# One core, audio-tower kernel: states in blocks of four batches, first kernel rows loaded by GpSimd, y stored by SyncE between its loads

## The chip, the cores and the metric

The program runs on one core of one Trainium2 chip. The metric is the device time of one launch in microseconds (us). The core has TensorE (PE; PEld is its weight load), VectorE (DVE), ScalarE (ACT), GpSimd (POOL) and SyncE (SP, which only issues transfers). SBUF is the on-chip memory of 128 partitions, PSUM the memory that TensorE writes into, DRAM the memory outside. All DMA transfers run on the core's 16 DMA engines.

## The reference

The input x is 128 batches of 125 time steps with 256 channels. Cut to what matters:

```python
h = tok(x)                                    # a causal filter of 32 taps along time, then (s @ Wv.T) @ Wo.T + biases; 126 steps out
h = h + ssm(layernorm(h))                     # per channel: a long convolution along time with a kernel K[channel, :], plus D * x
h = h + ffn(layernorm(h))                     # mixture of experts: a router chooses 2 of 8 experts per token

def ssm(x):                                   # batch, time, channel
    y = irfft(rfft(K, n) * rfft(x, n), n)[..., :L]     # L = 126 steps
    return y + x * D

def ffn(x):
    h = relu(relu(x @ rW1 + rb1) @ rW2 + rb2)           # rW1 256x1024, rW2 1024x1024
    scales = softmax(h @ rW3 + rb3); top 2; capacity 19 tokens per expert and batch
    ...                                                 # two matmul layers per expert, weighted sum
```

## The kernel before

There are four phases, each a block of five instruction streams (one per engine). A block ends in a barrier that all engines reach before any goes on.

**Tokens** (`phase_tokens`). 16 turns of 4 pairs of batches. In a turn PE does the filter (`ps_s<-conv,x_in`) of turn i and the projection (`ps_h`) of turn i-1: for each pair one bias matmul (L595, `sel` times `bias`, which takes 64 rows of the contraction) and 12 matmuls of 256 columns (L86 to L88). ACT rounds the filtered values (`s_hi`, L416), copies the projected ones to `xn` in SBUF (L425) and normalises them in place in `xn` (L406). DVE makes `s_lo` (L527), takes the layernorm statistics (L535 to L545) and gives ACT `shift` and `rstd`. SP loads x, and stores the projected values (before they are normalised) to `h_scratch` in DRAM (L274). POOL computes the convolution kernels K, stores them to `kern_scratch` in DRAM (L376) and then has nothing to do. After the last turns SP waits for that store and loads the first 64 channels' kernel rows to `rows_in` in 8 slots (`load_hankel`, L123), two of them before its last four stores and six behind them.

**States** (`phase_states`). The convolution of one channel is one matmul: a 126x126 Toeplitz matrix (stationary) times `xn[:, :, h]`, 128 batches at one channel (moving). 256 channels are 4 turns of 64; a turn is 16 units of 4 channels (one PSUM bank per unit, 8 banks), and 8 slots of 2 units. For each slot SP loads kernel rows (504 KB, runs of 512 B), DVE reverses them into `toep` (L657), PE does 8 channels (L673), ACT copies each unit's PSUM bank back over `xn` (L687), so that y takes the place of the normalised input. There is one `toep` and one `rows_in`, so a slot is copied when PE has done its last turn's, and loaded again when it has been copied. After two turns ACT itself issues the stores of the first 128 channels of y to DRAM:

```python
            for n in range(4):
                b = slice(n * B // 4, (n + 1) * B // 4)
                act.dma_start(y_dram[:, b, 0:P], xn[:, b, 0:P]).then_inc(y_stored, 16)
```

**Router** (`phase_router`). 32 groups of 4 batches. `xn` lies where the router's own tiles will be, so at the start SP stores the other 128 channels of y in six pieces (`store_left`, L881), and each engine waits for the pieces (`left_gone`) under the tiles that it writes first. Behind the first two pieces SP loads group 0 of y (L887); DVE adds it to `c_h` (L1090), takes statistics, ACT normalises, PE transposes (L1258). ACT rounds router weight W1 to `w1_hi` (L1068), PE runs layer 1 of group 0 (L86 to L88, 48 matmuls). W2 (`raw_w`, 4 MB) is loaded by SP behind all of y's pieces (L896); ACT rounds it in 8 pieces (L1064), DVE and POOL make `w_lo` (L849), and PE waits for the last of them before layer 2 of group 0. From then on the loop over groups runs.

**Experts** (`phase_experts`) is not touched.

Buffers: `y_dram` is (time, batch, channel); y of one batch and time step is 256 channels side by side, so a store of 128 channels moves runs of 512 B.

Of the kernel before, what the change touches and what calls it, by code (L numbers as in the profile page):

```python
# [13 lines left out]
P = 128  # L14
# [19 lines left out]
LPAD = 256  # L34

# [83 lines left out]
def load_hankel(eng, scratch, hankel, i, s):  # L119

    n = HANKEL // HANKEL_SLOTS
    rows = bass.AP(scratch["kern"].tensor, (i * HANKEL + s * n) * LPAD, [[1, T], [LPAD, n], [1, P]])
    eng.dma_start(hankel["rows"][:, s * n:(s + 1) * n, :], rows).then_inc(hankel["loaded"][s], 16)  # L123


def phase_tokens(nc, A, scratch, xn, hankel):
# [3 lines left out]
    with ExitStack() as ctx:  # L130
# [24 lines left out]
        sel_f32 = sb("sel_f32", [2 * PART, T])  # L155
        sel = sb("sel", [2 * PART, T], F32R)
        bias = sb("bias", [2 * PART, 2, C], F32R)
# [7 lines left out]
        h1 = xn  # L165
# [89 lines left out]
        def _(sp):  # L255
# [36 lines left out]
        def _(pool):  # L292
# [79 lines left out]
            for c in range(CC):  # L372
# [4 lines left out]
                           kern[:, :, P - T:2 * P]).then_inc(kern_out, 16)  # L377

        @block.scalar
        def _(act):  # L380
# [19 lines left out]
            def normalise(i, k):  # L400
                if k == 0:
                    wait_apart(act, norm_ready, i + 1, passed_act)
                for j in range(2):
                    n = 2 * k + j
                    b = xn[:, bass.ds(2 * (i * STEP + k) + j, 1), :].rearrange("p o c -> p (o c)")
                    act.activation(b, b, ACT.Identity, bias=shift[:, n:n + 1], scale=rstd[:, n:n + 1])\  # L406
                       .then_inc(norm_done, 1)
# [34 lines left out]
        def _(dve):  # L442
# [17 lines left out]
            for j in range(2):  # L460
                ch.step(dve.tensor_copy(bias[:, j], ps_b[0:2 * PART, 0:C]))
# [149 lines left out]
def phase_states(nc, A, scratch, xn, hankel, raw1):  # L611
# [9 lines left out]
    y_dram, rows_in, toep_loaded = scratch["y"], hankel["rows"], hankel["loaded"]  # L621
    with ExitStack() as ctx:
# [5 lines left out]
        y_stored = ctx.enter_context(nc.semaphore("y_stored"))  # L628
# [5 lines left out]
        def _(sp):  # L634
            def turn(i):
# [6 lines left out]
            with sp.Fori(1, TURNS_B) as i:  # L642
                turn(i)
            sp.dma_start(raw1[:], A["L0_ffn_rW1"].rearrange("(k p) n -> p k n", p=P)).then_inc(raw_in, 16)
# [1166 lines left out]
```

## Time and profile before

| | |
|---|---|
| median of 3 runs | 3249.26 us (3242.13 to 3254.14) |
| the profiled execution | 3242.92 us, its span 3241.1 us, mean granted TensorE clock 0.979 |
| busy share of the span | PE 96%, PEld 80%, DVE 62%, ACT 32%, POOL 37% |
| DMA | 203.40 MB, mean 63 GB/s |
| tokens phase | from 0 to about 252 us |
| states phase | about 252 to 383.5 us |
| router phase to the start of its layer 2 of group 0 | 383.5 to 441.7 us |

The profile takes one execution. The span is the time from its first to its last instruction; 1.8 us of the execution lie around it. PE's share is high over the whole, but not in every stage, and a row of 10 us or of one stage tells more than the mean. Matmul records overlap: PE's pace is the distance between the starts of two of them, and where rows are merged it is the duration divided by the count.

### The profile page before, as it was taken

How to read it: one execution, taken by the hardware profiler on the slowest of the kernel's cores; microseconds unless marked ns; L12 is line 12 of the kernel's file. 1: busy time of each engine (PE TensorE's matmuls, PEld its weight loads, DVE VectorE, ACT ScalarE, POOL GpSimd, SP SyncE). 2: the span in 40 equal slices, each digit the busy share in tenths (PEclk: the TensorE clock that was granted, in tenths of full speed). 3: DMA queues.
4: the chain of work that ended last, by engine and by line, in shares of the span. 5: the costliest groups of instructions: out<-in, count | busy, mean ns of one | idle time of the engine just before them, and what ended most of it. 6: DMA issues, size and time to landing. Idle time of an engine off the chain costs nothing. (4 is left out here: it accounts for less than half of the span.)

```text
span 3241.1 us, 49605 instructions
## 1 busy us (share of the span) xinstructions
PE 3097.3 (96%) x16147; PEld 2584.5 (80%) x16147; DVE 2008.5 (62%) x4337; ACT 1046.5 (32%) x1932; POOL 1190.8 (37%) x1018
## 2 busy tenths in 40 slices
PE   7898579999999999999999999999979999999998
PEld 6777558888888888888888888888758888888887
DVE  6872145556556556556556555565477788778875
ACT  3563223233233332332332332332233233333332
POOL 3920022222222222222222222222246677667755
PEclk9998789999999999999999999999979999999999
DMA  4459541121111211211211211211213323332232
GB/s 124 144 152 232 148 144 29 28 56 28 36 48 28 42 42 28 56 28 28 56 28 28 56 28 28 56 28 34 74 43 83 81 39 70 85 81 55 52 58 31
DMA packets 235840, 203.40 MB, mean 63 GB/s; under 512 B 84194, under 2 KB 214196, under 8 KB 233700
## 3 DMA queue, kind: packets, MB, share of 16 engines
q1 hardware_dynamic: 195830, 173.58, 19.6%
q0 software_dynamic: 21968, 20.19, 5.4%
q10 hardware_dynamic: 17950, 8.46, 0.9%
q8 instruction: 51, 0.84, 0.1%
q14 instruction: 41, 0.34, 0.0%
HBM read 110.05 MB, written 92.14 MB: 62 GB/s over the span
## 5 line engine op out<-in xcount | busy, mean ns | idle before, releaser
L86 PE MATMUL ps_m<-a_hi,w_hi 128*128 128x504 f32 x2048 | 807.4, 394 | 20.3 <-DVE w_lo L849 20.3
L88 PE MATMUL ps_m<-a_hi,w_lo 128*128 128x504 f32 x2048 | 796.0, 389 | 0.0
L87 PE MATMUL ps_m<-a_lo,w_hi 128*128 128x504 f32 x2048 | 795.8, 389 | 0.0
L1002 ACT ACTIVATE relu<-ps_m,rb 128x504 f32<-128x504 f32 x512 | 349.2, 682 | 1221.6 <-PE ps_m L88 1221.6
L971 POOL CAST a_part<-a_rest 128x504 bf16<-128x504 f32 x256 | 182.5, 713 | 1401.9 <-DVE a_rest L1127 1401.9
L86 PEld LDWEIGHTS ps_m<-a_hi,w_hi 128*128 128x128 f32 x2048 | 385.4, 188 | 98.4 <-DVE w_lo L849 20.7
L88 PEld LDWEIGHTS ps_m<-a_hi,w_lo 128*128 128x128 f32 x2048 | 385.1, 188 | 80.1
L87 PEld LDWEIGHTS ps_m<-a_lo,w_hi 128*128 128x128 f32 x2048 | 385.6, 188 | 75.1
L1124 DVE CAST a_part<-relu 128x504 bf16<-128x504 f32 x256 | 108.3, 423 | 533.0 <-ACT relu L1002 531.4
L1733 PE MATMUL ps_o<-d_w,d_a_hi 128*128 128x512 f32 x1216 | 429.0, 397 | 0.0
L1630 ACT ACTIVATE d_relu<-ps_d,d_b 128x512 f32<-128x512 f32 (+1 forms) x320 | 208.3, 666 | 555.9 <-PE ps_d L88 531.2
L1735 PE MATMUL ps_o<-d_w,d_a_lo 128*128 128x256 f32 x1216 | 341.2, 281 | 0.0
L1648 DVE TENSOR_TENSOR d_a_lo<-d_relu,d_a_hi 128x512 fp32r<-128x512 f32 (+1 forms) x320 | 323.5, 1011 | 11.0
L973 POOL TENSOR_TENSOR a_part<-a_rest,a_part 128x504 bf16<-128x504 f32 x256 | 310.6, 1213 | 20.5
L1733 PEld LDWEIGHTS ps_o<-d_w,d_a_hi 128*128 128x128 f32 x1216 | 228.2, 188 | 54.5
L1646 DVE CAST d_a_hi<-d_relu 128x512 fp32r<-128x512 f32 (+1 forms) x320 | 229.5, 717 | 60.0 <-ACT d_relu L1630 58.8
L86 PE MATMUL ps_d<-d_x_hi,d_w_hi 128*128 128x512 f32 (+1 forms) x640 | 244.9, 383 | 6.6 <-DVE d_x_lo L1689 3.1
L88 PE MATMUL ps_d<-d_x_hi,d_w_lo 128*128 128x512 f32 (+1 forms) x640 | 243.5, 380 | 0.7 <-issue 0.7
L87 PE MATMUL ps_d<-d_x_lo,d_w_hi 128*128 128x512 f32 (+1 forms) x640 | 243.4, 380 | 0.0
L1735 PEld LDWEIGHTS ps_o<-d_w,d_a_lo 128*128 128x128 f32 x1216 | 229.7, 189 | 1.2
L86 PE MATMUL ps_m<-xT_hi,w_hi 128*128 128x504 f32 x512 | 203.5, 397 | 2.5 <-DVE xT_lo L1106 2.5
L1119 DVE TENSOR_TENSOR a_lo<-relu,a_hi 128x504 fp32r<-128x504 f32 x256 | 200.2, 782 | 8.8
(262 smaller groups left out, 4608.0 us busy)
## 6 DMA issues: line engine op xcount, KB each, us to landing
rows_scratch<-rows SPq DMA_DIRECT2D x32, 608.0 KB, 7.3
d_rows<-rows_scratch SPq DMA_DIRECT2D x7, 2432.0 KB, 8.7
w_raw<-in_L_ffn_eW SPq DMA_DIRECT2D x16, 1024.0 KB, 11.7
h_scratch<-xn SPq DMA_DIRECT2D x64, 252.0 KB
rows_in<-kern_scratch SPq DMA_DIRECT2D x32, 504.0 KB
c_h<-h_scratch SPq DMA_DIRECT2D x32, 504.0 KB
c_y<-y_scratch SPq DMA_DIRECT2D x32, 504.0 KB
result<-c_h SPq DMA_DIRECT2D x32, 504.0 KB
```

The lines of the kernel that those rows point to most:

```text
L86: pe.matmul(out, w_hi, x_hi, start=start, stop=False)
L87: pe.matmul(out, w_hi, x_lo, start=False, stop=False)
L88: return pe.matmul(out, w_lo, x_hi, start=False, stop=stop)
L971: pool.tensor_copy(a2_part[1][:, t], rest).then_inc(a2_mid_ready, 1)
L973: pool.tensor_tensor(a2_part[2][:, t], rest, a2_part[1][:, t], ALU.subtract).then_inc(a2_low_ready, 1)
L1002: act.activation(relu[:, t % RELU], ps_m[t % MM][:, 0:GT], ACT.Relu, bias=bias[:, t:t + 1]).then_inc(relu_done, 1)
L1119: dve.tensor_tensor(a1_lo[:, t], relu[:, t % RELU], a1_hi[:, t].bitcast(F32), ALU.subtract)\
L1630: act.activation(relu[:, t % RELU, 0:n], ps_m[t % MM][:, 0:n], ACT.Relu, bias=b1[:, bass.ds(e * HC + t, 1)]).then_inc(relu_done, 1)
L1646: dve.tensor_copy(a_hi[s][:, t, 0:n], relu[:, t % RELU, 0:n]).then_inc(hi_ready, 1)
L1648: dve.tensor_tensor(a_lo[s][:, t, 0:n], relu[:, t % RELU, 0:n], a_hi[s][:, t, 0:n].bitcast(F32), ALU.subtract).then_inc(lo_ready, 1)
L1733: pe.matmul(ps_o[r][:, 0:2 * C], a_hi[s][:, k, rows_at], w2[q][:, k].rearrange("p h c -> p (h c)"), start=(k == 0), stop=(k == HC - 1))
L1735: last = pe.matmul(ps_o[r][:, 0:C], a_lo[s][:, k, rows_at], w2_hi[q][:, k], start=False, stop=(k == HC - 1), skip_group_check=True)
```

## The change

It has these parts, of which none changes the arithmetic.

1. **Layout.** The normalised input, and y, now lie as (time, block of 4 batches, channel, 4 batches), in SBUF and in `y_dram`. So ACT's normalise writes its 256 channels 16 B apart; PE's moving operand in the states phase is 32 pieces of 4 neighbouring values where it was 128 single values 1 KB apart; a store of 64 channels moves runs of 1 KB, a load of group 0 of y one run of 4 KB per partition, and DVE's add reads y 16 B apart. `xn` is one block longer: the projected values `h1` lie one block further on than the normalised ones, and ACT waits once per turn for its own earlier activations (`norm_done`).
2. **Bias matmul.** `sel` and `bias` have 126 rows, the added ones zero in `sel`.
3. **First kernel rows.** POOL loads all 8 slots right after its store of the kernels; SP does not.
4. **Stores of y.** ACT issues none. SP issues, turn by turn, the loads of the next 8 slots and then four stores of the turn's 64 channels; at the end W2's 8 loads, and the first 32 of the last 64 channels. 32 channels (`Y_LEFT`) are left to the router phase in place of 128. W1 is loaded behind the first 8 slots.

Cut to its core:

```diff
+BLK = 4
+Y_LEFT = 32
-        sel = sb("sel", [2 * PART, T], F32R)
-        bias = sb("bias", [2 * PART, 2, C], F32R)
+        sel = sb("sel", [T, T], F32R)
+        bias = sb("bias", [T, 2, C], F32R)
-        h1 = xn
+        normed = xn[:, 0:B * C].rearrange("p (k c b) -> p k c b", c=C, b=BLK)
+        h1 = xn[:, BLK * C:(B + BLK) * C].rearrange("p (b c) -> p b c", c=C)
...
-            sp.wait_ge(kern_out, 16)
-            for s in range(2):
-                load_hankel(sp, scratch, hankel, 0, s)
             turn(TURNS, load=False)
-            for s in range(2, HANKEL_SLOTS):
-                load_hankel(sp, scratch, hankel, 0, s)
...
+            pool.wait_ge(kern_out, 16)
+            for s in range(HANKEL_SLOTS):
+                load_hankel(pool, scratch, hankel["rows"], hankel["first_in"][s // 4], 0, s)
...
+                if k % 2 == 0 and k:
+                    wait_apart(act, norm_done, 2 * (i * STEP + k), passed_act)
-                    act.activation(b, b, ACT.Identity, bias=shift[:, n:n + 1], scale=rstd[:, n:n + 1])\
+                    to = normed[:, bass.ds(2 * i + n // BLK, 1), :, n % BLK].rearrange("p o c -> p (o c)")
+                    act.activation(to, b, ACT.Identity, bias=shift[:, n:n + 1], scale=rstd[:, n:n + 1])\
...
+            def store(c0, n, upto):
+                sp.wait_ge(y_ready, upto)
+                for k in range(0, B // BLK, 8):
+                    sp.dma_start(y_dram[:, k:k + 8, c0:c0 + n], x[:, k:k + 8, c0:c0 + n]).then_inc(y_stored, 16)
+
+            for i in range(1, TURNS_B):
                 for s in range(SLOTS):
-                    wait(sp, toep_ready, (i - 1) * SLOTS + s + 1)
-                    load_hankel(sp, scratch, hankel, i, s)
+                    sp.wait_ge(toep_ready, (i - 1) * SLOTS + s + 1)
+                    load_hankel(sp, scratch, rows_in, toep_loaded[s], i, s)
+                if i == 1:
+                    sp.dma_start(raw["w1"][:], A["L0_ffn_rW1"].rearrange("(k p) n -> p k n", p=P)).then_inc(raw_in, 16)
+                store((i - 1) * HANKEL, HANKEL, i * UNITS)
+            sp.wait_ge(toep_ready, TURNS_B * SLOTS)
+            for k in range(HC):
+                sp.dma_start(raw["w2"][:, k], A["L0_ffn_rW2"][k * P:(k + 1) * P]).then_inc(raw2_in[k], 16)
+            store((TURNS_B - 1) * HANKEL, C - Y_LEFT - (TURNS_B - 1) * HANKEL, TURNS_B * UNITS - Y_LEFT // CH)
             sp.wait_ge(raw_in, 16)
-            sp.wait_ge(y_stored, 64)
...
-                        last = pe.matmul(ps[n % BANKS][0:T, c, :], toep[:, n * CH + c, :], xn[:, :, bass.ds(h, 1)].rearrange("p b o -> p (b o)"),
+                        last = pe.matmul(ps[n % BANKS][0:T, c, :].rearrange("p (k b) -> p k b", b=BLK),
+                                         toep[:, n * CH + c, :],
+                                         x[:, :, bass.ds(h, 1), :].rearrange("p k o b -> p k (o b)"),
...
-            for n in range(4):
-                b = slice(n * B // 4, (n + 1) * B // 4)
-                act.dma_start(y_dram[:, b, 0:P], xn[:, b, 0:P]).then_inc(y_stored, 16)
...
-        LEFT = [slice(0, 4), slice(4, 16), slice(112, B), slice(16, 48), slice(48, 80), slice(80, 112)]
+        LEFT = [slice(0, 1), slice(1, 4), slice(28, 32), slice(4, 12), slice(12, 20), slice(20, 28)]
         def left_gone(eng, upto):
+            eng.wait_ge(y_stored, 16 * 16)
...
-            for k in range(HC):
-                sp.dma_start(raw["w2"][:, k], A["L0_ffn_rW2"][k * P:(k + 1) * P]).then_inc(raw2_in[k], 16)
...
-                dve.tensor_tensor(h2[:], h1[:], y[:], ALU.add).then_inc(h2_ready, 1)
+                dve.tensor_tensor(h2[:], h1[:], y[:].rearrange("p c b -> p b c"), ALU.add).then_inc(h2_ready, 1)
```

SP's stream from the last stores of the tokens phase to the start of the router phase, before (`h_scratch` are the projected values, `rows_in` a slot of kernel rows, `raw_w` first W1 and then W2, `c_h` and `c_y` group 0 of the projected values and of y):

```order
L274 DMA h_scratch<-xn 126x512 [waits h1_ready] x4
L123 DMA rows_in<-kern_scratch 126x8x128 [waits kern_out]
L123 DMA rows_in<-kern_scratch 126x8x128
L274 DMA h_scratch<-xn 126x512 [waits h1_ready] x4
L123 DMA rows_in<-kern_scratch 126x8x128 x6
...
L644 DMA raw_w<-in_L_ffn_rW 128x2x1024
L622 UNCONDITIONAL_BRANCH [waits y_stored,raw_in]
L862 UNCONDITIONAL_BRANCH [waits barrier_Pool_Activation_PE_DVE_SP_release]
L883 DMA c_h<-h_scratch 126x1024
```

The same stretch of SP's stream with the change:

```order
L277 DMA h_scratch<-xn 126x512 [waits h1_ready] x8
L132 UNCONDITIONAL_BRANCH [waits h1_stored2,h1_stored3,h1_stored1,h1_stored0]
L636 UNCONDITIONAL_BRANCH [waits barrier_Pool_Activation_PE_DVE_SP_release]
L125 DMA rows_in<-kern_scratch 126x8x128 [waits toep_ready] x8
L649 DMA raw_w<-in_L_ffn_rW 128x2x1024
L641 DMA y_scratch<-xn 126x8x256 [waits y_ready]
L641 DMA y_scratch<-xn 126x8x256 x3
...
L653 DMA raw_w<-in_L_ffn_rW 128x1024 [waits toep_ready]
L653 DMA raw_w<-in_L_ffn_rW 128x1024 x7
L641 DMA y_scratch<-xn 126x8x128 [waits y_ready]
L641 DMA y_scratch<-xn 126x8x128 x3
L626 UNCONDITIONAL_BRANCH [waits raw_in]
```

The eight first loads have left SP, and behind each turn's eight loads stand four stores of y (left out: the second and third such group), then the eight loads of W2 and four last stores; all of it is in front of the barrier.

The start of the router phase on SP before:

```order
L881 DMA y_scratch<-xn 126x4x128
L881 DMA y_scratch<-xn 126x12x128
L887 DMA c_y<-y_scratch 126x1024 [waits left_stored0]
L888 DMA raw<-in_L_ffn_rW 128x8x8
L890 DMA rb<-in_L_ffn_rb 128x8x1 x2
L892 DMA rb<-in_L_ffn_rb 128x8
L881 DMA y_scratch<-xn 126x16x128
L881 DMA y_scratch<-xn 126x32x128 x3
L896 DMA raw_w<-in_L_ffn_rW 128x1024 x8
```

And with the change:

```order
L890 DMA y_scratch<-xn 126x128
L890 DMA y_scratch<-xn 126x3x128
L896 DMA c_y<-y_scratch 126x1024 [waits left_stored0,y_stored]
L897 DMA raw<-in_L_ffn_rW 128x8x8
L899 DMA rb<-in_L_ffn_rb 128x8x1 x2
L901 DMA rb<-in_L_ffn_rb 128x8
L890 DMA y_scratch<-xn 126x4x128
L890 DMA y_scratch<-xn 126x8x128 x3
```

The pieces of y are a quarter as large, the load of y's group 0 also waits for all sixteen stores of the states phase, and W2's loads are gone from here. On POOL, behind its store of the kernels, stand the first loads:

```order
L373 DMA kern_scratch<-wo 128x2x254 [waits a_setup_pool]
L125 DMA rows_in<-kern_scratch 126x8x128 [waits kern_out]
L125 DMA rows_in<-kern_scratch 126x8x128 x7
L132 UNCONDITIONAL_BRANCH
```

Before, the branch to the barrier stood right behind the store there.

## Rows read from the trace of the kernel before

**Rows 1.** Busy time by stage: us, each engine, TensorE's granted clock, DMA share, GB/s
```profile
184.00:240.00 56.00, 54.66 (x382) 46.92 (x383) 39.28 (x157) 39.39 (x79) 0.96 (x1) 1.00 0.52 160
257.00:327.00 70.00, 70.00 (x320) 65.45 (x319) 17.01 (x26) 18.75 (x32) 0.00 (x0) 0.96 0.91 234
340.00:383.00 43.00, 42.41 (x192) 39.48 (x192) 2.74 (x4) 17.00 (x32) 0.00 (x0) 0.95 0.18 52
```

**Rows 2.** Waits from 240 to 450 us: who, for whom: us, times, longest
```profile
PE ps_x L1258 <- ACT c_x L987: 20.9, 1, 20.9
```

**Rows 3.** Timeline of PE and ACT: start, us, instruction, idle before
```profile
313.76 25.49 ACTq L695 DMA_DIRECT2D y_scratch<-xn  x4
340.40 42.41 PE L673 MATMUL ps_y<-xn,toep 126*126 x192 [13.28 <-ACT xn L687]
399.69 1.90 ACT L1068 CAST w_hi<-raw_w 128x2048 fp32r<-128x2048 f32 x1 [16.18 <-DMA y_scratch<-xn]
441.73 0.79 PE L86 MATMUL ps_m<-a_hi,w_hi 128*128 128x504 f32 x1 [20.28 <-DVE w_lo L849]
```

**Rows 4.** Timeline of DVE at the start of the states and router phases
```profile
255.96 3.65 DVE L657 COPY toep<-rows_in 126x1008 f32<-126x1008 f32 x6 [7.99 <-PEq L130]
393.86 1.22 DVE L1090 TENSOR_TENSOR c_h<-c_h,c_y 126x1024 f32<-126x1024 f32 x1 [38.27 <-DMA c_y<-y_scratch]
399.15 0.16 DVE L1100 SCALAR_TENSOR_TENSOR c_shift<-c_mv,c_rstd 126x4 f32<-126x4 f32 x1
```

**Rows 5.** Timelines of DVE and ACT: a tokens turn, and ACT's last turn
```profile
232.13 0.68 DVE L527 TENSOR_TENSOR s_lo<-ps_s,s_hi 128x504 fp32r<-128x504 f32 x1 [1.27 <-ACT s_hi L416]
248.09 4.04 ACT L406 ACTIVATE xn<-xn,shift,rstd 126x256 f32<-126x256 f32 x8 [2.60 <-DVE shift L545]
```

**Rows 6.** Timelines of SP and POOL: issues of transfers
```profile
384.18 0.91 SPq L881 DMA_DIRECT2D y_scratch<-xn  x2
388.98 0.33 SPq L887 DMA_DIRECT2D c_y<-y_scratch  x1
184.10 0.96 POOL L376 DMA_DIRECT2D kern_scratch<-wo  x1 [0.32 <-POOL wo L373]
```

**Rows 7.** Timeline of PE: the states phase and the filter of one turn
```profile
256.70 70.42 PE L673 MATMUL ps_y<-xn,toep 126*126 126x128 f32 x320 [15.75 <-DVE toep L657]
219.46 3.73 PE L586 MATMUL ps_s<-conv,x_in 125*128 125x126 f32 x32
```

**Rows 8.** DMA totals of 256:304, 243:246, 395:423 and 424:431 us
```profile
DMA packets 22308, 11.30 MB, mean 235 GB/s; under 512 B 309, under 2 KB 22306, under 8 KB 22306
DMA packets 605, 0.96 MB, mean 321 GB/s; under 512 B 55, under 2 KB 161, under 8 KB 605
DMA packets 14295, 7.86 MB, mean 281 GB/s; under 512 B 121, under 2 KB 14132, under 8 KB 14294
DMA packets 781, 2.83 MB, mean 404 GB/s; under 512 B 91, under 2 KB 91, under 8 KB 780
```

**Rows 9.** W2's roundings: ns min/median/max, first and last start
```profile
L1064 ACT CAST w_hi<-raw_w x8: 1042/1056/1069, 424.0 to 433.1; 128x1024 fp32r<-128x1024 f32 x8
L849 DVE TENSOR_TENSOR w_lo<-raw_w,w_hi x5: 1217/1218/1220, 435.9 to 440.5; 128x1024 fp32r<-128x1024 f32 x5
L849 POOL TENSOR_TENSOR w_lo<-raw_w,w_hi x3: 2346/2347/2516, 425.2 to 431.4; 128x1024 fp32r<-128x1024 f32 x3
```

**Rows 10.** Timeline of PE in a tokens turn, around one bias matmul
```profile
224.96 0.29 PE L88 MATMUL ps_h<-w_hi,s_lo 128*126 128x256 f32 x1
225.17 0.49 PE L595 MATMUL ps_h<-bias,sel 64*126 64x512 f32 x1
225.59 0.38 PE L86 MATMUL ps_h<-w_hi,s_hi 128*126 128x256 f32 x1
225.81 0.28 PE L87 MATMUL ps_h<-w_lo,s_hi 128*126 128x256 f32 x1
```

**Rows 11.** The page: TensorE's busy tenths in 40 slices of the span
```profile
PE   7898579999999999999999999999979999999998
```

More of the change, by code:

```diff
@@ L116, with load_hankel @@
 RSTD_STEPS = 2 + 3 * 3
-def load_hankel(eng, scratch, hankel, i, s):
+def load_hankel(eng, scratch, rows, loaded, i, s):
     n = HANKEL // HANKEL_SLOTS
-    rows = bass.AP(scratch["kern"].tensor, (i * HANKEL + s * n) * LPAD, [[1, T], [LPAD, n], [1, P]])
-    eng.dma_start(hankel["rows"][:, s * n:(s + 1) * n, :], rows).then_inc(hankel["loaded"][s], 16)
+    table = bass.AP(scratch["kern"].tensor, (i * HANKEL + s * n) * LPAD, [[1, T], [LPAD, n], [1, P]])
+    eng.dma_start(rows[:, s * n:(s + 1) * n, :], table).then_inc(loaded, 16)
 def phase_tokens(nc, A, scratch, xn, hankel):
@@ L460, in _ @@
             for j in range(2):
-                ch.step(dve.tensor_copy(bias[:, j], ps_b[0:2 * PART, 0:C]))
+                ch.step(dve.tensor_copy(bias[:, j], ps_b[0:T, 0:C]))
             for j in range(2):
@@ L620, in phase_states @@
     assert UNITS * CH == HANKEL and SLOTS == HANKEL_SLOTS
-    y_dram, rows_in, toep_loaded = scratch["y"], hankel["rows"], hankel["loaded"]
+    y_dram, rows_in, first_in, toep_loaded = scratch["y"], hankel["rows"], hankel["first_in"], hankel["loaded"]
+    x = xn[:, 0:B * C].rearrange("p (k c b) -> p k c b", c=C, b=BLK)
     with ExitStack() as ctx:
@@ L657, in turn @@
                     dve.tensor_copy(toep[:, h, :], rows_in[:, h, T - 1::-1]).then_inc(toep_ready, 1)
-            turn(0)
+            turn(0, first=True)
             with dve.Fori(1, TURNS_B) as i:
@@ L686, in turn, with phase_router @@
                     act.wait_ge(y_done, i * UNITS + n + 1)
-                    act.copy(xn[:, :, bass.ds(h, CH)], ps[n % BANKS][0:T].rearrange("p h b -> p b h")).then_inc(y_ready, 1)
+                    act.copy(x[:, :, bass.ds(h, CH), :],
+                             ps[n % BANKS][0:T].rearrange("p h (k b) -> p k h b", b=BLK)).then_inc(y_ready, 1)
             turn(0)
-            with act.Fori(1, TURNS_B // 2) as i:
+            with act.Fori(1, TURNS_B) as i:
                 turn(i)
-            act.wait_ge(y_ready, C // CH // 2)
-            for n in range(4):
-                b = slice(n * B // 4, (n + 1) * B // 4)
-                act.dma_start(y_dram[:, b, 0:P], xn[:, b, 0:P]).then_inc(y_stored, 16)
-            with act.Fori(TURNS_B // 2, TURNS_B) as i:
-                turn(i)
-def phase_router(nc, A, scratch, w, raw, y_left, result, d):
+def phase_router(nc, A, scratch, w, raw, raw2_in, y_left, y_stored, result, d):
     h1_dram, y_dram, rows_dram, meta_dram = scratch["h1"], scratch["y"], scratch["rows"], scratch["meta"]
@@ L819, in phase_router @@
         small_in = sem("small_in")
-        raw2_in = [sem(f"raw2_in{k}") for k in range(HC)]
         hi_done = sem("router_hi_done")
@@ L1766, in build @@
         far_space = ExitStack()
[L1767 to L1775 removed]
+        hankel = {"space": far_space, "first_in": [ctx.enter_context(nc.semaphore(f"first_in{n}")) for n in range(2)],
+                  "loaded": [ctx.enter_context(nc.semaphore(f"toep_loaded{n}")) for n in range(HANKEL_SLOTS)]}
+        raw2_in = [ctx.enter_context(nc.semaphore(f"raw2_in{k}")) for k in range(HC)]
+        y_stored = ctx.enter_context(nc.semaphore("y_stored"))
+        with nc.sbuf_tensor("xn", [T, (B + BLK) * C], F32) as xn:
+            phase_tokens(nc, A, scratch, xn, hankel)
+            far_space.close()
+            with nc.sbuf_tensor("raw_w2", [P, HC, HID], F32, side="right") as raw2:
+                with nc.sbuf_tensor("raw_w1", [P, CC, HID], F32, side="right") as raw1:
+                    raw = {"w1": raw1, "w2": raw2}
+                    phase_states(nc, A, scratch, xn, hankel, raw, raw2_in, y_stored)
+        y_left = xn[:, 0:B * C].rearrange("p (k c b) -> p k c b", c=C, b=BLK)
         w = {"place": sb("place", [T, GB * E]), "unchosen": sb("unchosen", [T, GB * E]),
```

40 lines of the change are left out of this document (15 added, 25 removed).

## The prediction

> **What bounds the kernel now.** I read the busy time by stage first, then the waits of the stretch that the change touches, then the timelines there. The change leaves the matmuls of the router's and the experts' loops alone, so whatever is gained lies before them. In the tokens phase PE is busy for 54.66 of the 56 us from 184 to 240, at full clock; in the states phase it is busy for all of 257 to 327, and again from 340 to 383; the DMA engines are at 0.91 in the first of these two stretches and at 0.18 in the second [rows 1]. The waits name what stops PE between the stages: 15.75 us for the first Toeplitz slot [rows 7], 13.28 us for ACT's copies [rows 3], 20.9 us at the first transposes of the router [rows 2] (they follow group 0's y, for which DVE waits 38.27 us [rows 4]) and 20.28 us for w_lo, that is for W2, which is loaded behind all of y [rows 3]. The 13.3 us are ACT's own doing: it spends 25.49 us on issuing four stores, and PE runs out of free banks meanwhile [rows 3]. So the stretch from 252 to 442 us is a chain of transfers that are late, and PE's pace is only one of its limits.
>
> **Start of the states phase.** DVE's first copy is at 255.96 [rows 4], though ACT's last normalise ends at 248.09 + 4.04 = 252.13 [rows 5]. What was late is the barrier: SP's last h1 stores share the DMA engines with the rows. With POOL loading these rows from about 188 us on, SP's last stores have the engines alone, and the copy should start at 252.5: 3.5 us sooner. POOL's price: its store of 256 descriptors takes 0.96 us to issue [rows 6], 3.75 ns for each; eight loads of 1008 descriptors would take 30 us, done by about 220 us beside DMA engines that are at 0.52 [rows 1]. Nothing on POOL stands behind them but the barrier. Free, as long as a descriptor costs under 8 ns ((252 - 188) / 8064).
>
> **PE's pace in the states phase.** 320 records take 70.42 us, 0.220 us each; the filter's matmuls, also f32 and of 126 columns, take 3.73 / 32 = 0.117 us each [rows 7]. The difference between them is the moving operand: neighbouring values there, values 1 KB apart here. And it does not go with the clock: after the idle time, with the mean clock at 0.95, the 192 records still take 0.221 us each [rows 1, 3]. I take this as a limit of the read, and expect four neighbours at a time to be read at the filter's pace. A channel is two records, so the phase would need 512 x 0.117 = 60 us of PE in place of 512 x 0.220 = 113; the bounds are these two. The Trainium skill says why, in SBUF — State Buffer, the part on Door 1: SBUF has lines of 16 B, and an access pays when each touches a new line. By that rule PE gets its full pace here, as the row of the filter suggests.
>
> **The list of transfers then sets the end.** SP issues everything in one order, and the barrier is behind it. Rates from [rows 8]: kernel rows (512 B runs) 235 GB/s; stores of 1 KB runs are not in the trace, they lie between 281 (512 B) and 321 (mostly 2 KB), and I take 321; weights (4 KB) 404. Then:
> - 24 slots of 0.516 MB at 235: 52.7 us
> - 12 stores of 1.03 MB at 321: 38.6 us (44.1 at 281)
> - W1, 1.05 MB, and W2, 4.19 MB, at 404: 13.0 us
> - the last 4 stores, 2.06 MB of 512 B runs, at 281: 7.3 us
> - 1.5 us until the first of them flows.
>
> Sum 113.1 us. I checked each wait in it: turn 0's y is there after about 18 us (PE 16 us at 0.94 us a unit, some of them at half clock), when rows and W1 still have 3 us to run; turn 1's and 2's are there long before SP comes to them. Slots arrive every 2.2 us and PE takes 1.9 us for one, so PE waits for rows in turns 2 and 3 and is done some 30 us before the list is. The list ends at 252.5 + 113.1 = 365.6.
>
> Behind it SP's h1 load and two small pieces, then y's group 0: before, the load was issued 3.9 us after the second piece (388.98 less 385.09) and DVE's add came 4.9 us later [rows 4, 6]. So the add is at 365.6 + 3.9 + 4.9 = 374.4 against 393.86: **-19.5 us**, the 3.5 and ACT's 13.3 included. The 8.26 MB of stores that stood behind the barrier are three quarters gone.
>
> **From the add to layer 1.** Before, ACT's rounding of W1 waited for pieces of y until 399.69 and took 1.90 us, so that normalise came 7.7 us after the add, though shift was ready at 399.15 + 0.16 [rows 3, 4]. With small pieces the rounding is done before; normalise comes at 5.5 us. The add itself reads y 16 B apart: 1.22 us at present, between that and twice that; I take 0.8 more. Together **-1.4 us**.
>
> **Layer 1 to layer 2.** W2 is in SBUF by then. The 20.3 us wait shrinks to the chain of roundings: ACT does 8 of 1.06 us between its relus, DVE 5 of 1.22 us behind its last split, POOL 3 of 2.35 [rows 9]. PE's last tile of layer 1 ends at 441.73 - 20.28 = 421.45 [rows 3]. ACT, which has four relus of some 0.6 us and eight roundings left when tile 3 is done 4.8 us before that, needs 11 us and is done at 427.6; DVE's four splits and five w_lo (6.1 us) from 419.5, half of the splits at twice their time beside POOL, end at 432.4, 11 us behind the last tile in place of 20.3: **-9.4 us**. This needs the pieces of y under those tiles to be gone, 2 MB at 281 GB/s, by then: they are, with over 10 us to spare.
>
> **Bias matmul.** In a turn the 256-column matmuls start 0.118 us apart; around L595 it is 0.21, 0.42 and 0.22 where 0.12, 0.22 and 0.12 would do: 0.4 us too much, four times a turn [rows 10]. It is the only matmul there with 64 rows, while the change from 128 to 125 rows for the filter shows no such step; with 126 rows it should be gone. Bounds: 0 and 1.6 us a turn. The next limit is near: DVE's spare time in the ring through s_hi is 1.27 us a turn [rows 5], and ACT's new wait for itself takes some 0.2 of it. So 1.1 us in each of the five turns after 184 us, and 2.5 us for the first turns, the last projection and the turns in which POOL slows DVE: **-8 us**. TensorEngine Tiling (Array Packing) in the Trainium skill, Key Properties, says that switching the tiling mode drains TensorE; by it the step goes, and the sum is as here. Without it the sum would have 0 in place of -8.
>
> **At nothing.** Normalise writes 256 values 16 B apart. 8 of them take 4.04 us now [rows 5]. ACT's copies write 16 B runs at full pace, and PE even at its slow pace takes a scattered value each 0.86 ns (0.220 us for 256), which is about ACT's own pace; so I take no cost. In the 31 other groups the slower add (at most 1.2 us) is hidden by PE, which is at 9 tenths or more in nearly every slice of 81 us after the sixth [rows 11].
>
> **Sum.** -19.5 - 1.4 - 9.4 - 8 = -38.3 us on the profiled execution's 3242.92: 3204.6. That execution was 6.3 us under the median of the runs shown, and I have no reason to expect the next ones to be low, so 3211.
>
> **Rivals.**
> - *No gain in the tokens phase* (20%). The 0.4 us may be weight loading or DVE's ring may be tighter. For it: DVE and ACT are busy 70% there [rows 1]. It gives 3219.
> - *PE keeps its pace in the states phase* (12%), so the layout does not do what it is for. Then PE, which starts 0.7 us behind DVE's first copy, ends at 253.2 + 113 = 366, turn 0's y comes at 28 us, the engines idle for some 6 us there and some more at the end; +8 us: 3219, with the former 3227.
> - *The transfers are faster than priced, or PE-bound turns gain all of 1.6 us* (12%). At 256 GB/s for rows and 340 for y the list is 7 us shorter: 3200, at best 3190.
> - *Slower: ACT's scattered writes* (4%). The rule of the 16 B lines speaks against this part: each value is on a line of its own. In my rows the mechanism costs PE 0.1 us per 256 values; that would be 0.1 x 128 = 13 us on ACT, half of it inside the slack of the ring: 3218. It decides the sign when an activation costs 0.42 us more ((38 + 16) / 128, with 1 us of slack a turn), that is 0.9 us in place of 0.5; at 0.55 more the kernel is slower by 0.5%. By the skill's sentence alone no size can be told.
> - *POOL's loads disturb or come late* (2%): at 15 ns a descriptor they end 60 us late, and the kernel is 20 us slower.
>
> The likeliest case has the other 50%; its own range, from the bounds of the store rate (+5.5), the rows (-4 to +3), the tokens (0 to -12) and the add (0.4), is 3197 to 3222. 8 times in 10 over all cases: 3190 to 3231. What a measurement can tell from no change is 0.5%, 16 us: the first three cases are all faster than 3233. Faster 0.92, within 0.5% 0.05, slower 0.03.
>
> **What the profile after would show.** L673 at 0.117 us a record (0.22 if wrong). ACT without issues. First toep copy near 250 or sooner with the tokens' gain, against 255.96. DMA share near 1.0 from the start of the states phase to the add, PE idle for some 12 us before turn 3, and 20 to 30 us before the router. PE's wait for w_lo near 11 us. L595 with 126 rows, the next start 0.22 us behind. L406 still 0.5 us apart. The prediction fails if SP's list has holes (a wait of SP for y_ready with the DMA engines idle), if 1 KB stores run at 512 B's rate, or if L406 is slower.

## The result, and the profile after

The changed kernel takes 3233.0 us, the median of 4 runs (3232.8 to 3233.6), where the kernel before takes 3250.0 (4 runs beside them, 3242.1 to 3254.1): a ratio of 0.9949, interval 0.9933 to 0.9966. Run again on another chip it was 0.9963 (0.9952 to 0.9975), with one long turn of 31.5 us there too. It is faster by 0.4 to 0.5%, 17 us by the medians where 38 were predicted, and its time lies above the predicted range, which ended at 3231. The profiled execution took 3233.57 us, its span is 3231.5 us; before they were 3242.92 and 3241.1. The four times of the kernel before scatter over 12 us, and its profiled execution is near the lowest of them. So the two profiled executions, which everything below compares, are only 9.4 us apart.

I compare the two executions at five places that both have. The first is the end of the tokens phase, which DVE's last `shift` marks. DVE's timeline of the kernel after, from the eleventh turn's shift to the first Toeplitz copy (start, us, instruction):

```profile
192.90 0.17 DVE L548 SCALAR_TENSOR_TENSOR shift<-mv,rstd 126x8 f32<-126x8 f32 x1
203.85 0.17 DVE L548 SCALAR_TENSOR_TENSOR shift<-mv,rstd 126x8 f32<-126x8 f32 x1
235.42 0.17 DVE L548 SCALAR_TENSOR_TENSOR shift<-mv,rstd 126x8 f32<-126x8 f32 x1
245.65 0.17 DVE L548 SCALAR_TENSOR_TENSOR shift<-mv,rstd 126x8 f32<-126x8 f32 x1
257.13 0.17 DVE L548 SCALAR_TENSOR_TENSOR shift<-mv,rstd 126x8 f32<-126x8 f32 x1
265.80 0.17 DVE L548 SCALAR_TENSOR_TENSOR shift<-mv,rstd 126x8 f32<-126x8 f32 x1
271.72 3.65 DVE L669 COPY toep<-rows_in 126x1008 f32<-126x1008 f32 x6 [5.76 <-PEq L132]
```

Turns take 10 to 11.5 us, and one takes 31.57. The last shift is at 265.80 where it was at 247.80, so the tokens phase, which was to be 8 us shorter, is 18 us longer. The waits of 184 to 240 us name what is missing (who, for whom: us, times, longest):

```profile
DVE s_lo L530 <- ACT s_hi L419: 20.0, 4, 17.1
PE ps_s L589 <- DMA x_in<-in_x: 17.0, 3, 9.7
```

PE's filter waits 17.0 us for x; the kernel before has no wait for x there. DVE's 17.1 for ACT is the same hole seen from an engine further down. Who holds x up is in the timelines of POOL and SP, and in the DMA queues of 200 to 210 us (q0 is POOL's, q1 SP's: packets, MB, share of 16 engines):

```profile
185.92 7.72 POOL L125 DMA_DIRECT2D rows_in<-kern_scratch  x8 [2.14 <-DMA kern_scratch<-wo]
```

```profile
189.12 4.80 SPq L252 DMA_DIRECT2D x_in<-in_x  x8
194.91 9.05 SPq L277 DMA_DIRECT2D h_scratch<-xn  x4
205.49 13.98 SPq L252 DMA_DIRECT2D x_in<-in_x  x8
226.73 4.33 SPq L277 DMA_DIRECT2D h_scratch<-xn  x4
```

```profile
q0 software_dynamic: 475, 1.52, 79.3%
q1 hardware_dynamic: 475, 0.44, 28.5%
```

POOL issues all eight loads in 7.72 us, 0.97 each, so that 4.1 MB are under way at once by 194 us. In the window shown POOL's queue moves 1.52 MB and SP's, with x and h1, 0.44; both have 475 packets, which are 3.2 KB on average in the one and 0.9 KB in the other. (The two shares sum to over 100% because the times of packets of two queues overlap.)

The waits are not the whole of the gap, because TensorE's granted clock falls with them. PE's timeline of the filter, then the stretch of 200 to 218 us (busy time of PE, PEld, DVE, ACT and POOL, then granted clock, DMA share, GB/s):

```profile
203.23 2.07 PE L589 MATMUL ps_s<-conv,x_in 125*128 125x126 f32 x8 [9.69 <-DMA x_in<-in_x]
209.49 2.07 PE L589 MATMUL ps_s<-conv,x_in 125*128 125x126 f32 x8 [4.20 <-DMA x_in<-in_x]
214.68 3.78 PE L589 MATMUL ps_s<-conv,x_in 125*128 125x126 f32 x16 [3.12 <-DMA x_in<-in_x]
200.00:218.00 18.00, 7.46 (x31) 6.89 (x32) 2.67 (x21) 1.53 (x3) 0.00 (x0) 0.50 1.05 232
```

After the first wait of 9.69 us the granted clock is 0.50, the lower level of 1.2 GHz, in all of this stretch; in the kernel before it is 1.00 in the same stretch. The turn's 32 filter matmuls take 7.9 us in place of 3.73 [rows 7]. The 17.0 us of waiting and these 4.2 us come to 21.2, about the 20.6 us by which this turn is longer than the one before it.

The states phase is close to what was predicted. SP's list, from its first rows to the last y stores, and PE:

```profile
272.44 13.31 SPq L125 DMA_DIRECT2D rows_in<-kern_scratch  x8
289.65 9.01 SPq L641 DMA_DIRECT2D y_scratch<-xn  x4
360.19 9.15 SPq L653 DMA_DIRECT2D raw_w<-in_L_ffn_rW  x8
369.39 12.05 SPq L641 DMA_DIRECT2D y_scratch<-xn  x4
388.51 0.32 SPq L896 DMA_DIRECT2D c_y<-y_scratch  x1
```

```profile
272.46 30.62 PE L685 MATMUL ps_y<-xn,toep 126*126 126x128 f32 x256 [17.24 <-DVE toep L669]
312.72 13.36 PE L685 MATMUL ps_y<-xn,toep 126*126 x96 [9.64 <-DVE toep L669]
343.09 17.05 PE L685 MATMUL ps_y<-xn,toep 126*126 x128 [12.81 <-DVE toep L669]
431.99 0.79 PE L88 MATMUL ps_m<-a_hi,w_hi 128*128 128x504 f32 x1 [12.98 <-DVE w_lo L858]
```

256 records of PE in 30.62 us are 0.120 us each, against 0.220 in [rows 7]; PE waits 12.81 us before turn 3 and is done with y at 360.14, while SP issues the last of its list until 381.4. The add follows in DVE's timeline, and in ACT's the first relu of each of the two layers:

```profile
393.01 1.97 DVE L1097 TENSOR_TENSOR c_h<-c_h,c_y 126x1024 f32<-126x1024 f32 x1 [35.66 <-DMA c_y<-y_scratch]
```

```profile
408.90 0.68 ACT L1009 ACTIVATE relu<-ps_m,rb 128x504 f32<-128x504 f32 x1 [4.43 <-PE ps_m L90]
440.42 0.68 ACT L1009 ACTIVATE relu<-ps_m,rb 128x504 f32<-128x504 f32 x1 [16.29 <-PE ps_m L90]
```

The same places of the kernel before are 393.86 for the add [rows 4], and 411.15 and 450.03 for the two relus. Stretch by stretch, in us:

| stretch | before | after | change | predicted |
|---|---|---|---|---|
| start to last shift | 247.80 | 265.80 | +18.0 | -8 |
| to first Toeplitz copy | 8.16 | 5.92 | -2.2 | -3.5 |
| to the router's first add | 137.90 | 121.29 | -16.6 | -16.0 |
| to layer 1's first relu | 17.29 | 15.89 | -1.4 | -1.4 |
| to layer 2's first relu | 38.88 | 31.52 | -7.4 | -9.4 |
| to the end of the span | 2791.1 | 2791.1 | 0.0 | 0 |

Their sum is -9.6 where -38.3 stood in the prediction: 26.0 of the 28.7 us between them are in the tokens phase. Two lines there are to be read against their price. First, normalise, by line (ns min/median/max, first and last start), 822 ns in L409 where L406 of the kernel before had 605; and ACT's timeline of its last eight, 5.33 us where [rows 5] has 4.04:

```profile
L406 ACT ACTIVATE xn<-xn,shift,rstd x128: 584/605/623, 50.7 to 251.5; - x112, 126x256 f32<-126x256 f32 x16
L409 ACT ACTIVATE xn<-xn,shift,rstd x128: 788/822/894, 47.5 to 270.6; - x112, 126x256 f32<-126x256 f32 x16
266.08 5.33 ACT L409 ACTIVATE xn<-xn,shift,rstd 126x256 f32<-126x256 f32 x8 [2.60 <-DVE shift L548]
```

The records of neighbouring activations overlap, so ACT's pace is less than the 605 or 822 ns: all 128 keep ACT busy for 68.5 us before and 88.9 us after, 0.16 us more for each. Second, the bias matmul, in PE's timeline of a turn, which does as forecast: neighbours at 0.12, then 0.12 and 0.24 us around it, where [rows 10] has 0.21 and 0.42:

```profile
220.13 0.28 PE L90 MATMUL ps_h<-w_hi,s_lo 128*126 128x256 f32 x1
220.25 0.40 PE L598 MATMUL ps_h<-bias,sel 126*126 126x512 f32 x1
220.49 0.28 PE L88 MATMUL ps_h<-w_hi,s_hi 128*126 128x256 f32 x1
```

So three things meet in one stretch, two of which I had left at nothing. The experiments take them apart.

### The profile page after: what moved, and what is told of

It reads as the page before. It is cut to its first block and busy times, and to the rows that moved or that the text cites. A ratio compares the mean times of both kernels' runs of the same rounds, so it can differ in the third digit from the quotient of the medians.

```text
span 3231.5 us, 49743 instructions
## 1 busy us (share of the span) xinstructions
PE 3032.8 (94%) x16147; PEld 2547.7 (79%) x16147; DVE 2027.8 (63%) x4337; ACT 1065.6 (33%) x1932; POOL 1224.6 (38%) x1026
## 3 DMA queue, kind: packets, MB, share of 16 engines
q1 hardware_dynamic: 191910, 177.71, 18.9%
## 5 line engine op out<-in xcount | busy, mean ns | idle before, releaser
L978 POOL CAST a_part<-a_rest 128x504 bf16<-128x504 f32 x256 | 206.3, 806 | 1378.0 <-DVE a_rest L1134 1378.0
```

Of the source, the lines that this page charges most:

```text
L978: pool.tensor_copy(a2_part[1][:, t], rest).then_inc(a2_mid_ready, 1)
```

## The experiments

Ratios are to the kernel before, run beside each kernel on the same chip; "last shift" is the start of DVE's last `shift` in the profiled execution. Three groups of kernels ran, each beside its own runs of the kernel before (medians 3243.5, 3244.7 and 3242.8 us).

**One: the first rows by SP again**

```diff
+            sp.wait_ge(kern_out, 16)
+            for s in range(0, 2):
+                load_hankel(sp, scratch, hankel["rows"], hankel["first_in"][s // 4], 0, s)
             turn(TURNS, load=False)
+            for s in range(2, HANKEL_SLOTS):
+                load_hankel(sp, scratch, hankel["rows"], hankel["first_in"][s // 4], 0, s)
...
-            pool.wait_ge(kern_out, 16)
-            for s in range(HANKEL_SLOTS):
-                load_hankel(pool, scratch, hankel["rows"], hankel["first_in"][s // 4], 0, s)
```

> The changed kernel with the first eight slots of kernel rows loaded by SP again, two behind the last loads of x and six behind the last h1 stores, and POOL loading nothing. Theory A: POOL's eight loads, all issued at 186 to 194 us, fill the DMA engines, so x comes late and PE stands 17 us at the filter (31.6 us between two shifts in place of 10.7). Then this kernel has no such gap, the first Toeplitz copy comes near 254 us in place of 271.7, and the time is 3215 to 3219 us. Theory B: the gap comes from ACT, which now waits for its own writes before it overwrites and writes each value 16 B apart. Then the gap stays and the time is 3230 to 3237.

3218.4 us, 0.9917 (0.9896 to 0.9938); by the ratios that is 10 to 15 us under the changed kernel. The gap is gone: the last turns take 10.7 to 11.1 us each. DVE's timeline at its end:

```profile
245.21 0.17 DVE L551 SCALAR_TENSOR_TENSOR shift<-mv,rstd 126x8 f32<-126x8 f32 x1
252.97 2.46 DVE L672 COPY toep<-rows_in 126x1008 f32<-126x1008 f32 x4 [7.59 <-PEq L132]
259.92 0.69 DVE L672 COPY toep<-rows_in 126x1008 f32<-126x1008 f32 x1 [4.49 <-DMA rows_in<-kern_scratch]
```

Last shift at 245.21 against 265.80: POOL's loads cost the tokens phase 20.6 us. Theory B falls, since ACT's waits and writes are all still there. But of these 20.6 us the add keeps only 7.4 (385.57 against 393.01), because the eight slots now stand behind the barrier: from first copy to add it is 132.6 us, against 121.3 with POOL's loads. Loading early is worth 11 us in the next phase and cost 21 in this one.

**Two: POOL's loads alone, in the kernel before.** The same eight loads on POOL, and none of turn 0's on SP; nothing else is changed.

> The kernel before with one part of the change alone: POOL loads the first eight slots of kernel rows behind its store of the kernel. Theory A: the same gap of some 20 us opens in the tokens phase, and 3.5 us come back at the start of the states phase: 3262 to 3268 us against 3250 for the kernel before. Theory B: no gap here, since ACT's writes are as before: 3245 to 3251.

3258.1 us, 1.0043 (1.0030 to 1.0056): 14.6 us over the kernel before. A turn of 27.3 us opens, in which PE waits for x:

```profile
209.27 2.07 PE L584 MATMUL ps_s<-conv,x_in 125*128 125x126 f32 x8 [10.95 <-DMA x_in<-in_x]
```

The last shift is at 266.58, 18.8 us later than before, and of these 3.5 are back at the first Toeplitz copy (271.22 against 255.96): both as Theory A has it, with ACT's writes side by side and the bias of 64 rows. (The kernel before took 3243.5 us here, not 3250, so the time is below the range that was written.) POOL's loads alone make the kernel slower.

**Three: half of the loads**

> The changed kernel with POOL loading only four of the eight slots, at once when the kernel is stored, and SP the other four behind the last h1 stores. If the wait for x comes from the bytes that POOL's queue holds at once, 2.06 MB in place of 4.13 are through in half the time: PE waits for x about 7 us in place of 17 and the longest distance between shifts is 20 to 22 us in place of 31.5. The four late slots cost 2.06 MB at 235 GB/s, 8.8 us, behind the barrier: 3228 to 3234 us in all, near the changed kernel. If any burst from POOL opens the same gap, it stays at 31 us and the time is 3238 to 3242.

3223.6 us, 0.9928 (0.9906 to 0.9950). The waits of 184 to 240 us:

```profile
PE ps_s L595 <- DMA x_in<-in_x: 7.7, 2, 4.0
```

7.7 us for x in place of 17.0, and a longest turn of 21.5 in place of 31.6: the cost goes with the bytes that are queued at once. The time came out 4 us under what I had expected, with the add at 386.47.

**Four: the loads spread over the turns, still on POOL**

```diff
             for s in range(HANKEL_SLOTS):
+                if s % 2 == 0 and s:
+                    pool.wait_ge(x_loaded[STEP - 1], 32 * (13 + s // 2))
```

> The changed kernel with POOL's eight loads spread: two slots when the kernel is stored, two more each behind the x of turns 13, 14 and 15. 1.03 MB at 235 GB/s is 4.4 us a turn, and a turn of 10.3 to 11 us leaves the engines some 5 us. If the gap comes from the 4.1 MB that are queued at once, no turn is over 13 us, the first Toeplitz copy comes at 252 to 256 us, SP's list stays at its 109.6 us, and the time is 16 to 20 us under the changed kernel's. If any load of POOL's own queue holds SP's x up, whatever its size, each of the turns from 12 to 15 is 4 us or more longer, and the gain is under 6 us.

3217.3 us, 0.9918 (0.9901 to 0.9934), and 15 us under the 3232.2 of the changed kernel beside it. That is between the two theories, nearer to the first. The list keeps its length, 120.4 us from first copy to add. But of the turns behind the twelfth shift two, of 12.1 and 15.5 us, are long, the first copy is at 257.74, and PE still waits for x:

```profile
PE ps_s L591 <- DMA x_in<-in_x: 5.7, 3, 3.6
```

So 1 MB in POOL's queue beside x still costs a turn up to some 5 us (15.5 in place of 10.7 in experiment one). When these loads leave is in the timelines of POOL and SP; the second pair goes off 2.1 us before the next turn's x, the third 0.6 us:

```profile
198.71 1.91 POOL L125 DMA_DIRECT2D rows_in<-kern_scratch  x2 [9.65 <-DMA x_in<-in_x]
200.81 4.52 SPq L252 DMA_DIRECT2D x_in<-in_x  x8
212.25 1.91 POOL L125 DMA_DIRECT2D rows_in<-kern_scratch  x2 [11.63 <-DMA x_in<-in_x]
212.88 4.49 SPq L252 DMA_DIRECT2D x_in<-in_x  x8
```

**Five: and W2 out of the list.** The former, with W2's eight loads issued behind the last pieces of y, in the router phase.

> The former kernel, and W2's eight loads taken out of the states phase's list (where they take 9.1 us ahead of the last y stores) and issued behind the last pieces of y in the router phase, as before the change. If SP's list sets the router's start, the add comes 9 us sooner, and W2, issued 9 to 18 us behind c_y's load, is there before ACT rounds it 26 us behind it: 8 to 9 us faster than the former kernel. If the roundings then wait for W2, the wait for w_lo grows from 13 us by what W2 is late: 0 to 5 us faster.

3212.1 us, 0.9899 (0.9882 to 0.9915), 5.2 us under the former, where 8 to 9 were expected if the list sets the start and 0 to 5 if the roundings wait. From first copy to add it takes 112.9 us in place of 120.4; between the two layers' first relus 31.9 in place of 30.9. So the list does set the router's start (7.5 us), and W2 costs at most 1 us of that behind it: PE's wait for w_lo is 13.0 us in both. The last shift is 2.7 us later, by one more long turn (14.5 us), and that took the rest.

**Six: the same by SP, behind each turn's x**

```diff
+                if rows:
+                    wait(sp, kern_out, 16)
+                    for s in range(2 * (i - TURNS + 4), 2 * (i - TURNS + 4) + 2):
+                        load_hankel(sp, scratch, hankel["rows"], hankel["first_in"][s // 4], 0, s)
                 if store:
...
-            with sp.Fori(1, TURNS - 1) as i:
+            with sp.Fori(1, TURNS - 4) as i:
                 turn(i)
-            turn(TURNS - 1, load=False)
+            for i in range(TURNS - 4, TURNS):
+                turn(i, load=i < TURNS - 1, rows=True)
...
-            pool.wait_ge(kern_out, 16)
-            for s in range(HANKEL_SLOTS):
-                load_hankel(pool, scratch, hankel["rows"], hankel["first_in"][s // 4], 0, s)
```

> The changed kernel, with the first eight slots of kernel rows issued by SP, two in each of the last four turns behind that turn's loads of x, nothing on POOL, and W2 behind the last pieces of y. If what cost time was only that rows and x are under way together, rows that stand behind x in one queue cost x nothing: turns of 10.7 to 11.5 us from the twelfth on, the first Toeplitz copy at 245 to 251 us in place of 260 with POOL's loads spread, the list of 112.9 us unchanged: 8 to 14 us faster than the version with POOL's spread loads and W2 late, some 0.986 of the kernel before. If the turns are as long as with POOL (12 to 15 us), the transfers' sum is what counts and not the queue: the same time.

3203.9 us, 0.9868 (0.9847 to 0.9890), 8 us under experiment five: the fastest version that computes what the reference does. DVE's last four shifts, and SP's issues of one turn, x and then rows:

```profile
214.83 0.17 DVE L550 SCALAR_TENSOR_TENSOR shift<-mv,rstd 126x8 f32<-126x8 f32 x1
226.35 0.17 DVE L550 SCALAR_TENSOR_TENSOR shift<-mv,rstd 126x8 f32<-126x8 f32 x1
237.71 0.17 DVE L550 SCALAR_TENSOR_TENSOR shift<-mv,rstd 126x8 f32<-126x8 f32 x1
246.38 0.17 DVE L550 SCALAR_TENSOR_TENSOR shift<-mv,rstd 126x8 f32<-126x8 f32 x1
252.29 5.59 DVE L669 COPY toep<-rows_in 126x1008 f32<-126x1008 f32 x9 [5.75 <-PEq L132]
```

```profile
210.33 3.71 SPq L252 DMA_DIRECT2D x_in<-in_x  x8
214.08 1.82 SPq L125 DMA_DIRECT2D rows_in<-kern_scratch  x2
```

Turns of 10.2 to 11.5 us behind the twelfth shift, with the same bytes as in experiment five, and the DMA share of 184 to 240 us is 0.86 in place of 0.80. No wait for x is left. The first Toeplitz copy, at 252.29, is 8.1 us sooner than in experiment five and 1.3 later than I had expected.

What protects x is thus that the rows stand behind it; whether they must stand in the same queue isn't shown. Two things changed together. In experiments four and five the rows left shortly before x or while x was being issued, and here they leave behind it. And POOL's queue carried the eight loads in packets of 3.2 KB on average (1280 for 4.13 MB), while SP's queue has 8171 packets and 4.13 MB more here than in experiment four, so 0.5 KB each (totals of 184 to 250 us). No run has POOL's loads issued just behind x.

**Seven: bias of 64 rows again.** `sel` and `bias` of the changed kernel get 2 * PART rows.

> The changed kernel with sel and bias of 64 rows again, as before the change, so that the bias matmul is 64 rows beside its neighbours' 128. If the 126 rows take 0.4 us off each of a turn's four groups on PE and PE sets the turn, the turns are 1.1 to 1.6 us longer here: first Toeplitz copy 5 to 10 us later, 3238 to 3243 us. If ACT and DVE set the turn by now, as ACT's 0.82 us for a normalise in place of 0.605 suggests, then under 3 us: 3233 to 3236.

3235.0 us, 0.9969 (0.9959 to 0.9980), against 0.9949 and 0.9963 for the changed kernel: 2 to 6 us. The time fits the second expectation, the places fit the first: its late turns take 11.7 to 11.8 us again, its last shift is at 271.46 in place of 265.80, and its first Toeplitz copy at 277.38 in place of 271.72. In the changed kernel the 126 rows are worth 5.7 us of the tokens phase. The next experiment shows that they are worth more without the scattered writes.

**Eight: the bias matmul of 126 rows alone, in the kernel before**

> The kernel before with one part of the change alone: sel and bias of 126 rows. ACT's normalise writes side by side as before. By the comparison of the runs with side-by-side writes (tenth turn 9 us sooner) and 0.4 us for each of a turn's four groups: PE sets these turns, the first Toeplitz copy comes 10 to 14 us sooner, 3231 to 3236 us where the kernel before takes 3245. If PE's pace there did not set the turns, under 4 us.

3231.1 us, 0.9959 (0.9945 to 0.9974), 13.6 us from this one edit, about as much as the whole change gains (12.5 us beside the same runs). Last shift and first copy:

```profile
233.74 0.17 DVE L545 SCALAR_TENSOR_TENSOR shift<-mv,rstd 126x8 f32<-126x8 f32 x1
241.88 3.65 DVE L657 COPY toep<-rows_in 126x1008 f32<-126x1008 f32 x6 [7.97 <-PEq L130]
```

The last shift is 14.1 us sooner than before. Late turns are 10.2 us long where they were 11.8: 1.6 us, the whole of the four 0.4. The eleventh shift is at 183.60 for 192.24, 8.6 us sooner; between experiment seven (196.10) and the changed kernel (192.90) it is 3.2. My reading is that ACT, slowed by the writes, sets part of the turns there, and a faster PE waits for it. The waits from 110 to 190 us agree: PE waits 12.4 us here for DVE's `s_lo`, which is made from ACT's `s_hi`, and 16.1 in the changed kernel, while ACT waits 29.4 us here for PE and 19.9 there.

**Nine: normalise writes side by side**

```diff
-                    to = normed[:, bass.ds(2 * i + n // BLK, 1), :, n % BLK].rearrange("p o c -> p (o c)")
+                    to = xn[:, bass.ds((2 * (i * STEP + k) + j) * C, C)]
```

> The changed kernel, where normalise writes the 256 values of a batch side by side instead of 16 B apart (so the states phase computes on values in another order; all its reads and writes are as in the changed kernel). If the scattered write is what takes an activation from 0.605 to 0.822 us, it is back at 0.60 here. If it also lengthens the turns: 8 x 0.2 us a turn of which PE's wait of 1.3 us goes, 0.5 to 1.3 us a turn, 3215 to 3228 us; if it is hidden in the turn, 3231 to 3235. The gap at 204 to 235 us stays in both.

3217.8 us, 0.9919 (0.9898 to 0.9940). An activation is back at 602 ns, with ACT's new wait for `norm_done` in place:

```profile
L409 ACT ACTIVATE xn<-xn,shift,rstd x128: 584/602/623, 46.8 to 254.5; - x112, 126x256 f32<-126x256 f32 x16
```

It is the placing of the values that lengthens the record by 0.22 us, not the wait. (This kernel leaves out the new order of the values, which its states phase still expects: it times the writes and is no version to use.) The eleventh turn's shift is at 183.18, against 192.90. The writes cost 9.7 us up to there, 0.9 a turn and within the 0.5 to 1.3 that I had expected; measured from experiment four, whose early turns fall out otherwise, it is 7.2 us. I had also expected the gap to stay, and it changed its shape: in place of one turn of 31.6 us there are three, of 14.9, 16.0 and 18.9, with 11.9 us of waiting for x.

**Ten: the same in the fastest version**

> The former kernel with normalise's writes side by side (the states phase then computes on values in another order). No load stands in x's way in either kernel, so the difference between the two is the price of writes 16 B apart. By the tenth turn of the earlier run with side-by-side writes, 9 us sooner, and turns of 10.2 in place of 10.8 us behind it: 8 to 12 us faster than the former. If ACT's 0.2 us for each of 128 activations are hidden and the earlier difference was chance in how the first turns fall out: under 3 us.

3191.9 us, 0.9832 (0.9810 to 0.9853), 12.0 us under experiment six. The last shift is at 235.36 against 246.38. Here no load stands in x's way, and with 126 rows of bias the scattered writes alone cost 11 us in the tokens phase.

## Why the prediction was wrong

The last shifts of the kernels make up a ledger of the tokens phase: 247.80 before; 233.74 with 126 rows of bias (-14.1); 245.21 with the scattered writes and all the rest of the change but POOL's loads (+11.5); 265.80 with those too (+20.6). Together +18.0.

The first two of these terms depend on their order. In the changed kernel, beside scattered writes, the 126 rows are worth 5.7 us and not 14.1 (experiment seven). If POOL's price is the same there, the writes beside 64 rows would come to some +3.1. The two together are -2.6 in either order, where the prediction has -8; POOL's loads are +20.6, where it has 0. These 5.4 and 20.6 us are the 26.0 that the tokens phase is off.

- **Bias matmul, predicted -8.** Mechanism right. The size is -14.1 in the kernel before and -5.7 in the changed one, so that -8 lies between by luck. I had cut the 1.6 us a turn to 1.1, for a ring through DVE that would bind next, and given all the early turns 2.5 us. By itself the edit gave its full 1.6 us a turn in the late turns and 8.6 us up to the eleventh shift; what takes from it in the changed kernel is, as I read the waits of experiment eight, ACT's writes, which I had at nothing. That the step goes with the 64 rows agrees with the sentence of the Trainium skill that I had cited, TensorEngine Tiling (Array Packing), Key Properties; that a drain is what the 0.4 us are, no run shows.
- **"At nothing": ACT's scattered writes.** Wrong: +11.5 beside 126 rows of bias, and 11.0 in the fastest version. I had argued that PE takes a scattered value in 0.86 ns "which is about ACT's own pace; so I take no cost". An activation of 256 values takes 0.822 us in place of 0.605. The mechanism stood among the rivals with a chance of 4% and 13 us of ACT, half of them inside slack: they are 20.4 us of ACT (88.9 less 68.5), of which 11.5 reach the end. The Trainium skill's rule in SBUF — State Buffer, Door 1, that an access pays when each value lies on a 16 B line of its own, I had used for PE's reads, where the trace agrees (0.220 to 0.120 us). ACT's written values are by the same rule each on a line of its own; I named that and gave it too little weight, and the trace agrees there too.
- **"POOL's price: free", +20.6.** This is the step that failed most. I priced POOL's issue (30 us; it took 7.72) and asked only whether it would end in time and who stood behind it on POOL. I did not ask what 4.1 MB, issued within 8 us, would do to transfers that PE waits for every turn. My condition "free as long as a descriptor costs under 8 ns" held, and it was not the condition. The mean share of 0.52 in [rows 1] did say that there was room, as experiment six shows; but the room is worth nothing when x has to share with what is ahead of schedule. The rival "POOL's loads disturb or come late" had 2%. Its 20 us are near the 20.6 by luck: they were worked out for loads that end 60 us late, and these were through before 220 us.
- **States start, predicted -3.5 behind the tokens.** Measured -2.2: the barrier no longer waits for SP, but ACT's last eight normalises take 5.33 us in place of 4.04, which is the other 1.3.
- **SP's list.** Right: 121.3 us from first copy to add, 121.9 predicted, with PE at 0.120 us a record, PE's wait before turn 3 of 12.8 (some 12), and the engines' share at 0.92 to 1.00. The rival "PE keeps its pace" falls, and the transfers are not faster than priced.
- **Add to layer 1, -1.4.** Measured -1.4. The add takes 1.97 us, in the predicted bounds.
- **Layer 1 to layer 2, predicted -9.4.** Measured -7.4: PE waits 13.0 us for w_lo in place of 11. POOL's three take 2.66 us by the median where [rows 9] has 2.35.
- **The range.** The parts that I had priced come to -41.7 us in the two executions (-14.1 for the bias, then -2.2, -16.6, -1.4 and -7.4), or to -33.3 with the bias at -5.7: around the -38.3 of the sum. The two parts at nothing are +32.1, or +23.7, and they make it -9.6. Each had a rival of its own, at 4% and at 2%, priced at 3218 us and at 20 us more than the 3211, which is the range's upper end. The range had no room for both at once, and both came.

What stays open: the early turns, up to some 190 us, fall out in one of two patterns (sixth shift at 122.2 to 122.5, or at 116.5 to 116.9) in kernels whose code there is the same, and I haven't found what decides it. At the eleventh shift the two patterns are 2.6 us apart (192.90 in the changed kernel, 190.33 in experiment four), at the twelfth 0.8 us the other way (203.85, and 204.6 in experiments four to six). So the terms of the ledger that compare kernels of different patterns are uncertain by 1 to 3 us. The changed kernel and experiment one share a pattern, and the 20.6 us are free of this. Each place was read from one profiled execution per kernel, and executions of one kernel differ by up to 13 us; whether the patterns are behind that isn't known.

## What to carry to other kernels

A transfer that is moved to an earlier time, on another queue, is priced by what else is under way then: count the bytes that it puts in at once, and compare with the slack of the load that the busiest engine waits for in each turn. Loads that are ahead of need are best issued behind the urgent ones, in portions; here, in the urgent loads' own queue, that turned +20.6 us into some 1 us (last shift 246.38 against 245.21 with no early loads) and kept the gain in the next phase. And a layout that helps the reader of a tensor is paid for by its writer: look at what the writer's engine has left in its ring before the cost is put at nothing.

## What the runs showed that I had not expected

- A load of 1008 descriptors took POOL 0.97 us to issue, and the store of 256 took 0.98 in the same timeline: the issue time does not grow with the descriptors, as I had scaled it from [rows 6].
- ACT reads 256 values side by side and writes them 16 B apart in 0.822 us, against 0.605 side by side; at ACT's pace it is 0.16 us more. Its copies of 16 B runs (L701) stay at 0.586 us for 512 values.
- The bias matmul of 64 rows between matmuls of 128 cost 0.4 us each time. Without it the kernel before is 13.6 us faster.
- With 475 packets each in 10 us, POOL's queue took 79.3% of the engines' time and SP's 28.5%; POOL's were 3.2 KB on average against 0.9. Equal counts look like turns taken packet by packet, but this is one window and an inference: from 190 to 200 us they were 539 and 383.
- The same loads of 512 B runs went in packets of some 3.2 KB from POOL's queue and of 0.5 KB from SP's.
- Behind the first wait for x (9.69 us) TensorE's granted clock was 0.50 until 218 us, so that waits of 17.0 us made the turn 20.6 us longer.
